# Twenty score blocks of a maximum taken as the first block plus relu of a difference, and a new list

**Trace summary.** One profiled execution on the slowest core, in us unless ns is written; L12 is line 12 of the kernel. 1 busy time (PEld: TensorE's weight loads), 2 busy tenths in 40 slices (PEclk: granted clock), 3 DMA queues, 4 the chain that ended last, 5 costly groups with the idle time before them and its releaser, 6 DMA issues.

```text
span 416.8 us, 8806 instructions; the slowest of 8 cores (413.9 to 416.8 us)
## 1 busy us (share of the span) xinstructions
PE 402.9 (97%) x3159; PEld 152.9 (37%) x3159; DVE 371.4 (89%) x783; ACT 336.5 (81%) x390; POOL 198.9 (48%) x278
## 2 busy tenths in 40 slices
PE   8799989999999999999999999999999999999996
PEld 8674532333332323332243332332323232532353
DVE  5868878999999999999999999999999999898634
ACT  1786646888989999999877888999998978788870
POOL 8854503133776656544220259665355362274220
PEclk9899988999999999999999999999999999999999
DMA  7723162623022402231313050225223231400002
GB/s 191 201 79 113 24 110 35 119 54 91 0 40 83 100 18 40 79 102 36 85 40 80 1 115 7 55 65 81 40 53 82 41 80 20 101 2 18 0 2 101
DMA packets 22517, 26.91 MB, mean 65 GB/s; under 512 B 5270, under 2 KB 15194, under 8 KB 22474
## 3 DMA queue, kind: packets, MB, share of 16 engines
q1 hardware_dynamic: 22474, 26.35, 27.3%
HBM read 18.72 MB, written 1.20 MB: 48 GB/s over the span
## 4 chain that ended last, share of the span: by engine, by line
PE 84%; DVE 7%; ACT 2%; POOL 2%; issue 2%; DMA 2%; SPq 1%; ACTq 0%; POOLq 0%; DVEq 0%
PE ps L690 28%; PE ps L643 20%; PE ps L664 13%; PE ps L592 4%; DVE peaks L1107 4%; PE ps L674 2%; PE ps L759 2%; PE ps L620 2%; PE ps L779 2%; PE ps L760 2%; PE ps L743 2%; PE ps L702 1%; PE ps L584 1%; PE ps L744 1%; DMA k_stack<-k_part 1%
## 5 line engine op out<-in xcount | busy, mean ns | idle before, releaser
L1107 DVE TENSOR_REDUCE peaks<-ps 128x1 f32<-128x512 f32 x448 | 282.6, 683 | 14.2 <-PE ps L643 11.3
L896 ACT ACTIVATE exps<-ps 128x1024 f32<-128x1024 f32 x256 | 249.8, 1023 | 23.3 <-PE ps L664 16.6
L643 PE MATMUL ps<-k_stack,q_stack 48*128 48x512 f16 x512 | 137.8, 385 | 1.7 <-DMA k_stack<-k_part 0.6
L690 PE MATMUL ps<-exps,v_ones 128*32 128x512 f32 x1024 | 135.8, 604 | 0.0
L664 PE MATMUL ps<-q_stack,k_stack 50*128 50x512 f16 x512 | 112.6, 382 | 2.0 <-ACT exps L896 1.4
L643 PEld LDWEIGHTS ps<-k_stack,q_stack 48*128 48x128 f16 x512 | 37.1, 93 | 115.8 <-DVE peaks L1107 84.4
L1362 POOL TENSOR_SCALAR peak_rest<-peak 128x4 f32<-128x4 f32 x32 | 7.1, 221 | 120.5 <-DVE peak L1112 90.4
L1104 DVE CUSTOM_DVE_ANT_0 ps<-ps,bias_max 128x512 f32<-128x512 f32 x64 | 42.8, 715 | 1.0 <-PE ps L643 0.9
L664 PEld LDWEIGHTS ps<-q_stack,k_stack 50*128 50x128 f16 x512 | 26.1, 94 | 38.1 <-ACT exps L896 26.1
L690 PEld LDWEIGHTS ps<-exps,v_ones 128*32 128x32 f32 x1024 | 20.4, 108 | 40.8 <-issue 36.6
L1248 POOL TENSOR_TENSOR early<-early,zero_col 128x512 f16<-128x512 f32 x16 | 16.6, 1040 | 21.3 <-DVE x_in L1132 14.9
(11 more groups left out here) (170 smaller groups left out, 449.6 us busy)
## 6 DMA issues: line engine op xcount, KB each, us to landing
bias_max<-bias_dram SPq DMA_DIRECT2D x16, 640.0 KB, 4.8
bias_exp<-bias_dram SPq DMA_DIRECT2D x32, 80.0 KB, 2.9
x_in<-in_x SPq DMA_DIRECT2D x4, 512.0 KB, 7.9
q_stack<-q_part SPq DMA_DIRECT2D x30, 64.0 KB, 2.4
k_stack<-k_part SPq DMA_DIRECT2D x30, 64.0 KB, 2.3
k_stack<-k_part SPq DMA_DIRECT2D x34, 32.0 KB, 2.0
q_stack<-q_part SPq DMA_DIRECT2D x34, 32.0 KB, 2.0
hid_parts<-in_w1t SPq DMA_DIRECT2D x1, 1024.0 KB, 12.2
```

The lines of the kernel that those rows point to most:

```text
L643: pe.matmul(ps[:, max_slot(place), :], q_stack[rows, n % SLOTS, queries], k_stack[rows, n % SLOTS, pair * CHUNK:(pair + 1) * CHUNK], start ...
L690: last = pe.matmul(ps[g * VCOLS:(g + 1) * VCOLS, ATT_BANK, :], v_ones[:, key_tile, n, :], exps[:, tile % RING, :], start=quad == 0, stop=q ...
L896: act.activation(exps[:, at:at + len(tiles), :], ps[:, bank:bank + len(tiles), :], ACT.Exp, scale=scale_of_exps).then_inc(ring_taken, 1)
L1107: dve.tensor_reduce(into, src, AX.X, ALU.max).then_inc(unit_done, 1)
```

**Starting point.**

- time, median of 3 runs: 417.99 us
- the profiled execution: 418.57 us, span 416.8 us on its slowest core
- TensorE busy: 402.9 us (97%)
- VectorE busy: 371.4 us (89%)
- ScalarE busy: 336.5 us (81%)
- GpSimd busy: 198.9 us (48%)
- the chain that ended last: TensorE 84%, VectorE 7%, ScalarE 2%
- mean granted TensorE clock, all cores: 0.988 to 0.991 of full speed

**Task.**

```python
xn = layernorm(x)
energy = einsum('bhqd,bhkd->bhqk', q, k) + bias_table[clip(rel)]   # q, k, v from xn, with biases
att = softmax(energy / (sqrt(C) * temp), axis=-1)                  # the maximum over all 2048 keys
out_a = einsum('bhqk,bhkd->bhqd', att, v) @ Wp + bp
h = gelu(xn @ (alpha1 * sign(w1)).T + b1)                          # exact gelu
out_f = h @ (alpha2 * sign(w2)).T + b2
return x + out_a + out_f
```

**Change tried.** For heads 4 to 13, in both chunks of queries, for the tile of 128 queries with number 2, the second pair of key blocks (512 keys of each half) no longer has its own maxima. GpSimd forms once, for each group of eight heads, the keys of the second block less those of the first, split in two parts again. TensorE makes queries times these differences, two blocks into a slot of the ring; ScalarE writes relu of them to SBUF; VectorE, taking the maximum of the first block, adds this in the same instruction: a + relu(b - a) is the larger of a and b. In heads 4 to 13 that is 40 maxima fewer, and 40 others with an addition. The difference keys lie in the room of the projection weights, and relu's results in that of the second half of the normalised keys' tokens. The whole list of letters is another one.

```diff
+RISE_HEADS = range(4, 14)
+RISE_TILES = ((0, 2), (1, 2))
 ORDER = """
-(33 lines)
+(16 lines: another order, with 20 D, 20 N and 10 V among them)
...
+RISES = [(QCHUNKS * n + c, s) for n in RISE_HEADS for c, s in RISE_TILES]
+COVERED = {UNITS * h + 2 * TPC + 2 * s + half for h, s in RISES for half in range(2)}
-    "m": [("max", u) for u in range(UNITS * ROUNDS)],
+    "m": [("max", u) for u in range(UNITS * ROUNDS) if u not in COVERED],
+    "D": [("rise", i) for i in range(len(RISES))],
+    "N": [("rise_keys", j, half, step) for j in RISE_J for half in range(2) for step in range(5)],
+    "V": [("rise_load", n) for n in RISE_HEADS],
...
 # TensorE
+            def rise(place, i):
+                bank = ring_slot(place)
...
+                for half in range(2):
+                    rows = slice(HALF * (1 - half), HALF * (1 - half) + SROWS)
+                    last = pe.matmul(ps[:, bank + half, :], q_stack[rows, n % SLOTS, queries],
+                                     rise_stack[rows, at % 2, :], start=True, stop=True)
+                last.then_inc(ring_ready, 1)
 # ScalarE
+            def take_rise(place, i):
+                act.wait_ge(ring_ready, place + 1)
+                if i >= 2:
+                    h, s = RISES[i - 2]
+                    act.wait_ge(unit_done, MAX_DONE[UNITS * h + 2 * s + 1])
+                bank = RING_BANKS[place % 2]
+                act.activation(rises[i % 2], ps[:, bank:bank + 2, :], ACT.Relu).then_inc(ring_taken, 1)
 # VectorE, in reduce_unit
+                elif (h, s) in RISES and pair == 0:
+                    i = RISES.index((h, s))
+                    if half == 0 and (h - QCHUNKS, s) not in RISES:
+                        dve.memset(peaks[:, h % 2, s, 2:4], -3.0e38)
+                    dve.wait_ge(ring_taken, RISE_DONE[i])
+                    dve.tensor_tensor_reduce(out=src, in0=src, in1=rises[i % 2][:, half, :], scale=1.0,
+                                             scalar=-3.0e38, op0=ALU.add, op1=ALU.max,
+                                             accum_out=into).then_inc(unit_done, 1)
 # GpSimd
+            def rise_keys(j, half, step):
...
+                    pool.tensor_tensor(rise_val[:, 0, :], keys[:, 0, second], keys[:, 0, first], ALU.subtract)
+                elif step == 1:
+                    link(pool.tensor_tensor(rise_val[:, 1, :], keys[:, 1, second], keys[:, 1, first], ALU.subtract))
+                elif step == 2:
+                    link(pool.tensor_tensor(rise_val[:, 0, :], rise_val[:, 0, :], rise_val[:, 1, :], ALU.add))
+                elif step == 3:
+                    link(convert(parts[:, HIGH_AT["k"], :], rise_val[:, 0, :]))
+                else:
+                    pool.tensor_tensor(parts[:, 1 - HIGH_AT["k"], :], rise_val[:, 0, :], parts[:, HIGH_AT["k"], :],
+                                       ALU.subtract).then_inc(rise_split, 1)
```

More of the change, by code:

```diff
@@ L47 @@
 HIGH_AT = {"q": 0, "k": 1}
+RISE_HEADS = range(4, 14)
+RISE_TILES = ((0, 2), (1, 2))
+RISE_J = sorted({n // (HEADS // KT) for n in RISE_HEADS})
 TAB = 768
@@ L91 @@
 ORDER = """
[L92 to L124, removed]
-"""
+B08oM1U2r7GWnn3nptMt4nt5rWtMwinnnjinGrptttjWtwnie6einjeEnjMettEptntfriwefijjFeWnetEnunqeftztFnEtijiq
@@ new lines @@
+jvmfFmmeesqKemmE%FfqmeEfvvmmFqmvFvmmqvvmm#mvZvvmmmvs%vmQmkvvmmmvvTgmmmllmmmllmmXmmlgmlkmmml&lmXmmmAm
+AXRmmXPTmXmmXPmXmXkmmmXPTX&mmXmPXmXmmmAmXmAm#XmlmadmlkcllNNmm%mXPXmmPXmmXmPTXmXmmPam%XmmXmXmmHNmmHmm
+XNmNP#mmkPmmNXmXPXmmmXPTXdmmXmmkHa&mmHmmhXSmPTmX#mNmPXmmXmNPhXmXNmmPXdmNXmmakmXVXmmPmmXmXPhTDmmdmX%P
+XmXm&hhmPmakhXmXh#VmPSXmdmXhPTmXhmmXPXmmmXPDVmmX%maXhmmHmmHmmdDmPmDkSXmmPmXmmVPTXmXmmPmaXhmhXmPhXm&k
+mmXPdXmXNmmmXPTmXXmmh%PmahmX#mHkmmHmmNPmmXdXNmmPmXmSmXmXPTkDmmmXPamhmXXmPmNmXmXPTXmmmXNdPDhmXmhmPmma
@@ new lines @@
+XkXmP&mmXm#XmdXmXmSmXXmNmm%N&XPmDmmXPhTXNkNmmmXPmmaXDmPTX#dmmmXPXNmmXhPXVmmmXPmamdkXhXmmPXmhmXPTVmX%
+hmmXPmmXmDPhmmXSykaymXmmXPmmXPTXmXmmPmdXmyy#&XmmkmDPXmamyymmDmDPmmXXmmdPXmmkXPXmmmXPammXHmmH%HHTmXmS
+my&yhdTmmXmXPXmmmXPhXmh%mXPXmmmXkPaXmXmmmXP#dXhmV&hmmXPDmmXPTXmXSmmhXPkmamXmXPDdmmmHHVmmXmkPh#mXhmPm
+VmPaTXmXmhmPXTdmXmmXmmbXPXhmmmkhXPXmmDOXm%mXShmXPh&mmaXHmmHhDhmmP%mmPmmXXmPdkmmXPmaXdX#mhmPTXmmXmmDS
+XmmXhTPXkmmXPTDmmmXPmadXXmmPmVmXmXPX&mmmXPXmmXmPakmXXmdm%P#mmXmXmmXPThDmmmXPXmmkXPSmamXdXPmm&XhhmPmh
@@ new lines, with unit_of @@
+XXmPTXmmPahmmXXOXmmPmDmXmkPmmXXmmPXm#mXmdPaXmmXm%PSX&mhhmXPdTmkmXmyymmXmXPmXmPaTmXmmXPXmmmkdXPXmmX&P
+Xmmyy#SXmXmPTmmXmayymXmyyXmmmXPXmmXmdPXkmX%mmPmXmPTaXmbXmmPmmXXmmPmXmX&PmdXmPakXmmXSPTXmmXPmXmdPXmmm
+XPmamXXmPmXdmmXPkXXTSPPaOXXdJJSXXJJXXOJXXPPPPJadJJ
+"""
+def unit_of(u):
+    if u < UNITS:
+        return 0, u // (2 * TPC), u % TPC, u // TPC % 2
+    return u // UNITS, u % UNITS // (2 * TPC), u % (2 * TPC) // 2, u % 2
+RISES = [(QCHUNKS * n + c, s) for n in RISE_HEADS for c, s in RISE_TILES]
@@ L184 @@
 LAST_PART = {"l": 1, "y": 1}
[L185 to L192, removed]
+IN_SLOT, IN_RING = "mTSO", "XlAHyD"
 def schedule():
@@ L203, in schedule @@
             if letter == "X":
-                args.append(1 - unit_of(count["m"] - 1)[3] if count["m"] else 0)
-            if letter in "XA" or args[-1] == LAST_PART.get(letter) or letter == "H" and args[-1] % 2 == 1:
+                args.append(1 - unit_of(ITEMS["m"][count["m"] - 1][1])[3] if count["m"] else 0)
+            if letter in "XAD" or args[-1] == LAST_PART.get(letter) or letter == "H" and args[-1] % 2 == 1:
                 ring += 1
@@ L223 @@
 HID_DONE = {(a[1], a[2]): a[0] + 1 for k, a in STEPS if k == "hidden"}
+LAST_MAX = [MAX_DONE[max(u for u in MAX_DONE if u // UNITS == h)] for h in range(ROUNDS)]
+RISE_DONE = [a[0] + 1 for k, a in STEPS if k == "rise"]
 SUM_DONE = {h: a[0] + 1 for k, a in STEPS if k == "sum" for h in a[1]}
@@ L302, in build @@
         xt_low = sb("xt_low", [P, CHUNKS, KT, CHUNK], F16)
-        w_high = sb("w_high", [P, 3, KT, EMB], F16)
-        w_low = sb("w_low", [P, 3, KT, EMB], F16)
+        w_parts = sb("w_parts", [P, 2, 3, KT, EMB], F16)
+        w_high, w_low = w_parts[:, 0], w_parts[:, 1]
         wproj = sb("wproj", [P, KT, EMB])
@@ L337, in build @@
         w2_raw = w_raw[:, KT * HIDDEN:].rearrange("p (m c) -> p m c", m=HT)
+        w_room = w_parts[:].rearrange("p x a k c -> p (x a k c)")
+        rise_part = w_room[:, 0:4 * CHUNK].rearrange("p (o a c) -> p o a c", o=2, a=2)
+        rise_stack = w_room[:, 4 * CHUNK:6 * CHUNK].rearrange("p (s c) -> p s c", s=2)
+        rises = [xt[:, QCHUNKS:].rearrange("p c k t -> p (c k t)").bitcast(F32).rearrange("p (o c) -> p o c", o=2)
+                 for xt in (xt_high, xt_low)]
+        rise_val = qk_val
         hid = early[:, 2 * CHUNK:6 * CHUNK].rearrange("p (m c) -> p m c", m=HT // 2)
@@ L381, in build @@
         rden_ok = sem("rden_ok")
+        rise_split = sem("rise_split")
+        rise_loaded = [sem(f"rise_loaded{s}") for s in range(2)]
         signs_ok, sums_ok, scales_ok, sign2_ok = sem("signs_ok"), sem("sums_ok"), sem("scales_ok"), sem("sign2_ok")
@@ L456, in load_stack, with load_rise @@
                                   HIGH_AT["q" if part is q_part else "k"], stack_loaded[slot])
+            def load_rise(n):
+                sp.wait_ge(rise_split, 2 * (RISE_J.index(n // (HEADS // KT)) + 1))
+                i = RISE_HEADS.index(n)
+                if i >= 2:
+                    sp.wait_ge(ring_taken, RISE_DONE[len(RISE_TILES) * (i - 1) - 1])
+                ch = HDIM * (n % (HEADS // KT))
+                for half in range(2):
+                    load_rows(rise_stack[:, i % 2, :], HALF * (1 - half), rise_part[ch:ch + HDIM, half, :, :],
+                              HIGH_AT["k"], rise_loaded[i % 2])
             def load_bias(n):
@@ L529, in _ @@
                     load_stack(*args)
+                elif kind == "rise_load":
+                    load_rise(*args)
                 elif kind == "bias":
@@ L677, in scores @@
                 last.then_inc(ring_ready, 1)
+            def rise(place, i):
+                bank = ring_slot(place)
+                h, s = RISES[i]
+                n, c = head_round(h)
+                at = RISE_HEADS.index(n)
+                if i % len(RISE_TILES) == 0:
+                    pe.wait_ge(rise_loaded[at % 2], 16 * 4 * (at // 2 + 1))
+                    pe.wait_ge(stack_loaded[n % SLOTS], 16 * STACK_LOADS * ((n - 1) // SLOTS + 1))
+                queries = slice((TPC * c + s) * P, (TPC * c + s + 1) * P)
+                for half in range(2):
+                    rows = slice(HALF * (1 - half), HALF * (1 - half) + SROWS)
+                    last = pe.matmul(ps[:, bank + half, :], q_stack[rows, n % SLOTS, queries],
+                                     rise_stack[rows, at % 2, :], start=True, stop=True)
+                last.then_inc(ring_ready, 1)
             def times_v(h, quad):
@@ L808, in _ @@
                     scores(*args)
+                elif kind == "rise":
+                    rise(*args)
                 elif kind == "pv":
@@ L947, in take_y @@
```

(19 more changed lines are left out.)

**Outcome.** New time over old: 1.0103, so slower.

The changed kernel takes 421.85 us (median of 4 runs, 420.89 to 423.17) against 417.86 us before (median of 4 runs); the ratio is 1.0103, with a 95% interval of 1.0087 to 1.012. One of the four runs before took 471.09 us, in a slower state that the ratios leave out; without it the median before is 417.73 us. It is 1% slower, where 1.3% faster was forecast.

A forecast was written before the change was run, and what follows sets the result against it. The prediction took ScalarE as the new bound, 96 to 97% busy from 80 to 400 us: (282.1 + 20.5) / 0.965 = 314 us instead of 320, so 418 - 6 = 412. It predicted 412.5 us, between 406 and 419.

The forecast's parts named there:

- VectorE, freeing the banks of the maxima, sets part of what TensorE takes: From 120 to 360 us, TensorE's blocks of a maximum alone take 0.21 to 0.32 us, against 0.22 shared by two exp blocks.
- relief: VectorE loses 40 plain maxima, 27.3 us; 40 adding ones give 1.3 us back; the balance is 26 us.
- ScalarE becomes the bound: From 120 to 360 us, 20.5 us of relus bring ScalarE to 235 of 240 us, so most of 26 us can't be cashed.
- trades 40 blocks for 40: TensorE swaps 40 blocks for 40 others; the forecast gave this no time.
- The 6 us: From 80 to 400 us, ScalarE at 96 to 97% takes 314 us instead of 320, about 6 us saved.
- The other side: ScalarE keeps two thirds of its 25.5 us of waiting; 252 instead of 240 us, kernel 430; slower by over 2%: 0.11.

**Why the prediction was wrong.**

**The main cause, first.** The kernel became slower in its opening, before any relu runs. The work goes in 32 rounds, one for each head and chunk of queries, and the first exp of round 4 came at 115.3 us on the slowest core before and at 119.7 us after, and from there to the end both need the same (301.5 and 301.6 us). That delay belongs to the opening of the new list: with this list and none of the new work, round 4 began at 121.4 us on the slowest core, and with the new work behind the old opening it began on no core later than 114.2 us. It has two parts. On the slowest core most of it goes with the clock: TensorE was granted half clock for some 17 us of the opening, on the slowest core of before for some 10. Over the 48 cores of six kernels with this opening each microsecond at half clock went with 0.45 us of delay, so 6.8 us more make about 3.1 of the 4.4, by this estimate. The rest, 1.3 us here and some 1.5 of the 2.1 us in the mean of the cores, belongs to the new opening at equal clock, and what in it takes this time isn't shown. A core of the changed kernel that spent only 3 us at half clock ended at 413.4 us, level with the fastest before (413.9), which had spent 7 there. The metric takes the worst of eight cores, and the new opening spreads them over 8 us instead of 3. What tips the clock on one core and not on its neighbour isn't shown; moving one suspected chain of operations took away the losses between 89 and 97 us and left the time at 422.17 us.

**"VectorE, freeing the banks of the maxima, sets part of what TensorE takes" failed.** This step made the whole relief worth something, and it rested on a misread row: a single block at 0.32 us stood right behind a float32 product, and blocks of the exps stand behind products for 0.32 us as well, in the trace of before too (at 214.90 us). With 40 maxima of the kernel before taken over 8 of their 512 columns, VectorE had 18.7 us less, and rounds 8 to 30 went from 241.4 to 240.4 us. The steps behind the maxima's blocks on TensorE, from start to start between 150 and 390 us, came to 51.4 and then 51.2 us. VectorE was 97% busy from 120 to 360 us and yet not what set the length.

**"ScalarE becomes the bound" failed too.** The relus were priced well: 20 of them took 20.7 us, 20.5 were expected. They also brought no loads of activation tables. The Trainium skill, "ScalarE: Activation LUTs", section "Table sets: the hidden batching unit", has relu in every table set; the trace agrees, with no load at relu's line. (The changed kernel has 16 loads and the one before 14, 1.28 us each; the new list without relus has 16 as well, so the two are the list's.) But with relu over 8 of 512 columns, 14.5 us less of ScalarE, the kernel took 421.97 us, the same. ScalarE simply filled room that it had.

**The step that was missing is TensorE.** The forecast noted that TensorE "trades 40 blocks for 40" and passed on. That was the answer: rounds 8 to 30 hold 2050 matmuls before and after, TensorE makes most of the chain that ended last in either (84% of the span and then 67%), and they took 241 us in either. Only fewer TensorE columns shortened this stretch by more than 1.2 us in the mean of the cores: with three in four products with the values at half their columns, 21 us less, it took 235.7 us in the kernel before and 235.5 us in the changed one (on a core without clock loss), and then the next engine stopped it, VectorE before the change, ScalarE after it. With the clock losses of its other cores the changed kernel gained 3.3 us by this, the one before 6.2. The 6 us that the forecast drew from a utilisation of 96 to 97% never had a mechanism.

**The relief itself was mis-sized.** It was forecast as 26 us, and VectorE's busy time fell by 18. The forecast multiplied counts by means, but the 448 plain maxima cover 282.6 us and not 448 x 0.683 = 306, as neighbours overlap: 80 fewer of them took 282.6 - 235.0 = 47.6 us off their group and not 54.6. The 40 adding ones make groups of 13.6 + 13.6 + 5.7 = 32.9 us and not 28.6, since each is followed by a read-out of its result, 0.14 us, which the forecast left out. (The groups' times overlap one another, so their balance, 14.7 us, isn't the engine's 18.) The size mattered little: 18.7 us less of this engine in the list of before gave 1 us of the stretch. In the new list the relief is needed, as that list with all the maxima took 261.2 us for rounds 8 to 30; but it buys only the 241 us that the old list had without it.

**The other side was named for the wrong reason.** ScalarE was to wait longer for its banks and take the kernel to 430 us. Its waits for exp blocks fell from 16.6 to 14.2 us. That the whole list was new, the opening included, was treated only as room to be used. Nothing in the forecast could have come out slower through the opening.

**What to carry to other kernels.**

Before work is moved between engines, look for the engine whose own instructions the change leaves alone: if the chain runs there, the stretch keeps its length, however busy the relieved engine is, and a cheap version of the relieved work (here 8 of 512 columns) prices the whole idea in one run. When an order is replaced as a whole, compare milestones stage by stage and on all cores: here a change to the maxima of rounds 8 to 27 was paid for before round 4. An order also belongs to the work it carries: with the two lists exchanged and the differing operations put in by hand, the kernels took 444.8 and 449.8 us.

**What the runs showed of the hardware.**

TensorE's granted clock fell on some cores and not on others of one program, without a long pause of the engine. In the changed kernel none of the gaps between matmuls from 57 to 96 us was longer than 1.1 us. The four cores whose clock fell between 89 and 93 us had stood for 1.04 to 1.10 us just before, the other four for 0.60 to 0.81 us; but with VectorE's chain of small operations moved, all eight stood for 1.02 us between 93 and 100 us and none fell. So such a gap isn't enough, and what decides isn't shown. The timeline before such a fall, here GpSimd's and VectorE's part of it on core 7 of the changed kernel, shows a second thing:

```profile
85.18 1.15 POOL L1389 TENSOR_TENSOR early<-early 128x512 f16<-128x512 f32 x1
86.29 1.16 POOL L1369 TENSOR_TENSOR q_part<-qk_val,q_part 128x512 f16<-128x512 f32 x1
```

```profile
85.34 1.01 DVE L1215 SCALAR_TENSOR_TENSOR hid_bound<-alpha,hid_bound 128x8 f32<-128x8 f32 x1
86.39 1.09 DVE L1217 TENSOR_SCALAR hid_bound<-hid_bound 128x8 f32<-128x8 f32 x1
87.51 0.17 DVE L1218 TENSOR_SCALAR hid_scale<-hid_bound 128x8 int32<-128x8 int32 x1
```

Operations of 128x8 elements took 1.01 and 1.09 us and ended when GpSimd's did (86.33 and 87.45 us); with GpSimd idle the same two took 0.17 us each, and the whole chain 1.33 us instead of 3.1. The Trainium skill, "SBUF — State Buffer", section "SBUF: two separate sides", calls the port pair of VectorE and GpSimd an exclusive lock, held for a whole instruction, against operations with two SBUF inputs or in a two-port mode. The trace agrees: the small operations last until GpSimd's end. Maxima of 512 columns from PSUM kept their 0.68 us beside GpSimd.
